# GpSimd's mid-block wait moved, a gate on the second image's loads, and nineteen buffers in the last phase

## The diff under test

GpSimd's wait ahead of the ninth gather of a block is on `psT_full[0]` (samples of the block four before turned) where it was on `psG_full[j]` (gram of the block six before ended); `psT_full` starts at 9 so that its values stay positive. The second image's load number 7 waits for the first image's last stores of values. In the last phase the pieces go through nineteen buffers where there were sixteen, the two `xr_mem` and `samp_mem` being the new ones; seven pieces are loaded ahead of the last image's sampling; and the loops over the images are unrolled.

```diff
+TURN_FULL = 9
+NB = 19
+IDLE = 7
@@ buffers
+        y_buf += [mem[:, :, :, :].rearrange("p c j n -> p (c j n)") for mem in xr_mem]
+        y_buf += [samp_mem[:, :, :, :].rearrange("p j r n -> p (j r n)")]
@@ sync: load_second(n)
+                    if n == EARLY:
+                        eng.wait_ge(v_st[1], PAIRS // 2 * 32 + 16)
                     eng.wait_ge(st0_used, len(AGAIN) if before is None else PAIRS + before + 1)
@@ sync: the end
+            def load_y(n):
+                b, j = divmod(n, NY)
+                eng.dma_start(y_buf[n % NB], x1_v[b, :, y_half[j], y_at[j]:y_at[j] + YB]).then_inc(y_ld[n % NB], 16)
...
+            image(B - 3, B - 2, B - 1, None)
+            eng.wait_ge(row_full[1][ROWS - 1], B * PAIRS + 1)
+            eng.wait_ge(st_used, (B - 2) * PAIRS + 1)
+            for j in range(2):
+                eng.wait_ge(v_st[j], B * (PAIRS // 2) * 32 + 16)
+                eng.wait_ge(x1_st[j], (PAIRS // 2) * 16 + 16)
+            for n in range(IDLE):
+                load_y(n)
+            image(B - 2, B - 1, None, None)
             for j in range(2):
                 eng.wait_ge(psG_full[j], B * PAIRS + GRAM_FULL)
                 eng.wait_ge(x1_st[j], B * (PAIRS // 2) * 16 + 16)
-                eng.wait_ge(v_st[j], B * (PAIRS // 2) * 32 + 16)
-            for j in range(NY):
-                eng.dma_start(y_buf[j], ...).then_inc(piece_ld[j], 16)
-            with eng.Fori(1, B) as b:
-                for j in range(NY):
-                    eng.wait_ge(y_st[j], b * 16)
-                    alone(eng)
-                    eng.dma_start(y_buf[j], ...).then_inc(piece_ld[j], 16)
+            for n in range(IDLE, NB):
+                load_y(n)
+            for n in range(NB, B * NY):
+                eng.wait_ge(y_st[n % NB], n // NB * 16)
+                load_y(n)
@@ gpsimd: gather, ahead of the ninth of a block
-                        eng.wait_ge(psG_full[j], b * PAIRS + i + GRAM_FULL - 2)
+                        eng.wait_ge(psT_full[0], b * (4 * PAIRS) + i * 4 + 2 * j + TURN_FULL - 8)
@@ tensor, vector and scalar: the last phase
-            with eng.Fori(0, B) as b:
+            for b in range(B):
```

More of the change, by code:

```diff
@@ L195, in deform_zca_kernel @@
         piece_ld = [sem(f"piece_ld{j}") for j in range(NY)]
+        y_ld = [*piece_ld, *(sem(f"y_ld{n}") for n in range(NY, NB))]
+        y_ld_from = [2 * 16 if n < NY else 0 for n in range(NB)]
         y_mm = sem("y_mm")
         y_add = sem("y_add")
-        y_st = [sem(f"y_st{j}") for j in range(NY)]
+        y_st = [sem(f"y_st{n}") for n in range(NB)]
         small = tsum[:, :, :].rearrange("p r n -> p (r n)")
@@ L351, in deform_zca_kernel @@
                   for p_n in patch for k in range(2)]
+        y_buf += [mem[:, :, :, :].rearrange("p c j n -> p (c j n)") for mem in xr_mem]
+        y_buf += [samp_mem[:, :, :, :].rearrange("p j r n -> p (j r n)")]
+        assert len(y_buf) == NB
         y_half = [j // (PIX // YB) for j in range(NY)]
@@ L452, in first_conv @@
                 load_a(0, 0, 0)
-            run(eng, image, first_conv)
+            def load_y(n):
+                b, j = divmod(n, NY)
+                eng.dma_start(y_buf[n % NB], x1_v[b, :, y_half[j], y_at[j]:y_at[j] + YB]).then_inc(y_ld[n % NB], 16)
+            image(None, None, None, 0)
+            first_conv()
+            image(None, None, 0, 1)
+            image(None, 0, 1, 2)
+            with eng.Fori(1, B - 2) as b:
+                image(b - 1, b, b + 1, b + 2)
+            image(B - 3, B - 2, B - 1, None)
[7 more added lines that the diff above has]
+            image(B - 2, B - 1, None, None)
             for j in range(2):
@@ L458, in _ @@
                 eng.wait_ge(x1_st[j], B * (PAIRS // 2) * 16 + 16)
-                eng.wait_ge(v_st[j], B * (PAIRS // 2) * 32 + 16)
-            for j in range(NY):
-                eng.dma_start(y_buf[j], x1_v[0, :, y_half[j], y_at[j]:y_at[j] + YB]).then_inc(piece_ld[j], 16)
-            with eng.Fori(1, B) as b:
-                for j in range(NY):
-                    eng.wait_ge(y_st[j], b * 16)
-                    alone(eng)
[L466 to L470, removed]
+            for n in range(IDLE, NB):
[3 more added lines that the diff above has]
+                load_y(n)
+            for n in range(NB):
+                eng.wait_ge(y_st[n], (B * NY - 1 - n) // NB * 16 + 16)
         @block.vector
@@ L926, in _ @@
                                        bz_sb[:, c:c + 1], ALU.mult, ALU.add))
-            with eng.Fori(0, B) as b:
+            for b in range(B):
                 eng.wait_ge(y_add, b * NY + Y_FREE)
                 for c in range(CC):
-                    eng.tensor_scalar(amap[:, c, :], pw[:, c, :], rs[:, c, bass.ds(b, 1)], None,
+                    eng.tensor_scalar(amap[:, c, :], pw[:, c, :], rs[:, c, b:b + 1], None,
                                       ALU.mult).then_inc(map_v, 1)
-                    eng.tensor_copy(cnow[:, c:c + 1], cst[:, c, bass.ds(b, 1)]).then_inc(map_v, 1)
+                    eng.tensor_copy(cnow[:, c:c + 1], cst[:, c, b:b + 1]).then_inc(map_v, 1)
                 eng.wait_ge(map_v, (b + 1) * (2 * CC))
-                alone(eng)
                 for j in range(NY):
@@ L939, in _ @@
                     for k in range(YB // 512):
-                        part = y_buf[j][:, k * 512:(k + 1) * 512]
+                        part = y_buf[(b * NY + j) % NB][:, k * 512:(k + 1) * 512]
                         ins = eng.scalar_tensor_tensor(part, y_bank[j % 2][k][:, :],
@@ L955, in _ @@
                 eng.sem_inc(free, SAMP_FREE)
+            for full in psT_full:
+                eng.sem_inc(full, TURN_FULL)
             eng.sem_inc(y_add, Y_FREE)
@@ L1256, in _ @@
             whiten_tensor(eng)
-            with eng.Fori(0, B) as b:
+            for b in range(B):
                 eng.wait_ge(map_v, (b + 1) * (2 * CC))
-                alone(eng)
                 for j in range(NY):
-                    eng.wait_ge(piece_ld[j], b * 16 + 48)
+                    n = b * NY + j
+                    eng.wait_ge(y_ld[n % NB], y_ld_from[n % NB] + n // NB * 16 + 16)
                     eng.wait_ge(y_add, b * NY + j - 1 + Y_FREE)
@@ L1265, in _ @@
                         mm = eng.matmul(y_bank[j % 2][k][:, :], amap[:, y_half[j], :],
-                                        y_buf[j][:, k * 512:(k + 1) * 512], start=True, stop=True)
+                                        y_buf[n % NB][:, k * 512:(k + 1) * 512], start=True, stop=True)
                     mm.then_inc(y_mm, 1)
@@ L1313, in samples_out @@
                 for h in range(CC):
-                    eng.wait_ge(psT_full[h], samples_turn(b, i, j) + 1)
+                    eng.wait_ge(psT_full[h], samples_turn(b, i, j) + TURN_FULL + 1)
                     eng.activation(sampT[:, h, :], psT[h][:, :], ACT.Copy).then_inc(psT_free[h], 1)
@@ L1331, in x1_out @@
                 for h in range(2):
-                    eng.wait_ge(psT_full[h], x1_turn(b, i, j) + 1)
+                    eng.wait_ge(psT_full[h], x1_turn(b, i, j) + TURN_FULL + 1)
                     eng.activation(x1T[:, 2 * h:2 * h + 2, :, 0:P].rearrange("p r c n -> p (r c) n"),
@@ L1399, in _ @@
             eng.activation(srt, tr, ACT.Sqrt).then_inc(wh_a, 1)
[L1401 to L1406, removed]
+            for n in range(B * NY):
+                b, j = divmod(n, NY)
+                eng.wait_ge(y_add, n + 1 + Y_FREE)
+                eng.dma_start(out_v[b, :, y_half[j], y_at[j]:y_at[j] + YB], y_buf[n % NB])\
+                   .then_inc(y_st[n % NB], 16)
 def kernel(x, L0_conv_offset_w, L0_conv_offset_b, L0_conv_mod_w, L0_conv_mod_b, L0_conv_kv_w,
```

## The program it belongs to

```python
# layer 0: deformable sampling on the group-normed x
h = gn(x)                                     # 32 groups, per image
off = conv3x3(h, offset_w) ; mod = 1 + tanh(conv3x3(h, mod_w))
v = conv1x1(h, kv_w)[:, C:]                   # 256 channels of values
s = bilinear(v, position + off) * mod         # 4 groups of channels, 4 corners each
x = x + conv1x1(s, out_w)
# layer 1: ZCA whitening over all images, in 16 groups of 16 channels
g = gn(x) ; cov = grouped_cov(g) + 1e-4 * I
x = x + (cov ** -0.5 @ (g - mean(g))) * weight + bias
```

## Where the time went without the edit

| what | value |
|---|---|
| median of three runs | 6084.97 us (6083.66 to 6087.77) |
| profiled execution, own time | 6087.83 us |
| its span | 6086.1 us |
| GpSimd busy | 3897.1 us, 64% |
| VectorE busy | 4890.5 us, 80% |
| TensorE busy | 4241.3 us, 70% |
| DMA, mean over the span | 263 GB/s |
| chain that ended last | GpSimd 64%, issue 21%, DMA 6%, PE 4%, DVE 3% |

### Its profile

How to read it: one execution, slowest core, us unless ns; L and a number is a source line. 1 busy time by engine, 2 the same in 40 slices (tenths; PEclk the granted TensorE clock), 3 DMA queues, 4 the chain that set the end, 5 groups by cost and what they waited for, 6 DMA issues and landing times.

```text
span 6086.1 us, 65522 instructions
## 1 busy us (share of the span) xinstructions
PE 4241.3 (70%) x16382; PEld 2665.2 (44%) x16382; DVE 4890.5 (80%) x12986; ACT 945.2 (16%) x1820; POOL 3897.1 (64%) x4120
## 2 busy tenths in 40 slices
PE   6677767777777777777767677777777554469876
PEld 3444445444444444444544444444444343344332
DVE  7898889888888889888988898888888665557654
ACT  1211111111111111111111111111111111100000
POOL 0177777777777777777777777777777777730000
PEclk9888989889888889888988898889998777779999
DMA  7888888888788778887878788787777554559999
GB/s 256 278 266 262 261 263 257 262 260 266 254 266 263 258 258 270 260 263 246 282 255 262 252 270 269 256 259 236 236 241 228 163 166 154 160 207 392 427 427 408
DMA packets 898763, 1600.70 MB, mean 263 GB/s; under 512 B 82864, under 2 KB 607792, under 8 KB 864816
## 3 DMA queue, kind: packets, MB, share of 16 engines
q0 software_dynamic: 196608, 537.13, 26.8%
q10 hardware_dynamic: 583472, 537.74, 25.8%
q1 hardware_dynamic: 118528, 524.32, 25.4%
HBM read 1061.99 MB, written 536.87 MB: 263 GB/s over the span
## 4 chain that ended last, share of the span: by engine, by line
POOL 64%; issue 21%; DMA 6%; PE 4%; DVE 3%; ACTq 1%; another core or an unknown queue 1%; POOLq 0%; SPq 0%; DVEq 0%; ACT 0%
POOL patch L1010 64%; DMA out_dram<-patch 4%; DMA patch<-x 1%; PE psT L1265 1%; ACTq L1404 1%; PE psO L1265 1%; DMA v<-vring 1%; PE psA L1265 1%; DMA patch<-x_dram 0%; DVE vring L566 0%; PE psA L1119 0%; PE psG L1265 0%; PE psI L1265 0%; PE psO L1119 0%
## 5 line engine op out<-in xcount | busy, mean ns | idle before, releaser
L1010 POOL DMA_INDIRECT patch<-v,index x4096 | 3887.9, 949 | 1503.5 <-issue 1503.5
L1119 PE MATMUL psA<-wB,xa_mem 128*128 128x364 f32 x3664 | 1395.4, 524 | 533.5 <-DVE taps L578 531.6
L686 DVE TENSOR_TENSOR patch<-patch,psI 128x384 f32<-128x384 f32 x2048 | 1035.8, 547 | 541.1 <-DMA patch<-v,index 519.8
L1119 PEld LDWEIGHTS psA<-wB,xa_mem 128*128 128x128 f32 x3664 | 728.8, 212 | 1095.5 <-DVE taps L578 731.4
L1179 PE MATMUL psG<-x1T 128*128 128x129 f32 x4096 | 689.2, 338 | 683.7 <-DVE gram L722 680.2
L1151 PE MATMUL psO<-sampT,wO_sb 128*128 128x512 f32 x2048 | 968.5, 617 | 1.6 <-ACT sampT L1315 0.8
L1179 PEld LDWEIGHTS psG<-x1T 128*128 128x128 f32 x4096 | 646.9, 248 | 712.4 <-DVE gram L722 395.1
L1298 ACT ACTIVATE vring<-vring 128x512 f32<-128x512 f32 x512 | 320.3, 626 | 2389.5 <-DVE vring L566 2389.5
L1151 PEld LDWEIGHTS psO<-sampT,wO_sb 128*128 128x128 f32 x2048 | 390.5, 201 | 399.2 <-issue 397.1
L1165 PE MATMUL psT<-ident,xr_mem 128*128 128x128 f32 x2048 | 308.8, 300 | 313.3 <-DVE xr_mem L713 310.6
L705 DVE TENSOR_TENSOR samp_mem<-patch,psI 128x256 f32<-128x256 f32 x1024 | 430.6, 421 | 60.4 <-DVE psI L701 6.8
(11 more groups left out here) (227 smaller groups left out, 2988.8 us busy)
## 6 DMA issues: line engine op xcount, KB each, us to landing
v<-vring ACTq DMA_DIRECT2D x256, 1024.0 KB, 10.2
xr_mem<-x_dram SPq DMA_DIRECT2D x130, 1024.0 KB, 6.6
x<-xr_mem ACTq DMA_DIRECT2D x128, 1024.0 KB
xa_mem<-x_dram SPq DMA_DIRECT2D x125, 1024.0 KB, 10.7
xs_mem<-x_dram SPq DMA_DIRECT2D x103, 1024.0 KB, 6.6
patch<-v,index POOLq DMA_INDIRECT x4096
patch<-x SPq DMA_DIRECT2D x64, 1024.0 KB, 12.8
out_dram<-patch ACTq DMA_DIRECT2D x64, 1024.0 KB, 49.4
```

What stands on the lines that cost most here:

```text
L686: eng.tensor_tensor(two, two, w4[:, 2 * v:2 * v + 2, 0:3].unsqueeze(3).to_broadcast([P, 2, 3, CG]), ALU.mult)
L1010: eng.indirect_dma_start(out=patch[n][:, t, :], out_offset=None, in_=v2_flat[k], in_offset=bass.IndirectOffsetOnAxis(ap=index[:, at:at + 1 ...
L1119: mm = eng.matmul(conv_bank[wide][r][:, 0:NA], row, wB[:, c, :], start=(c == 0), stop=(c == CC - 1))
```

## A guess before measuring

The prediction took GpSimd's 4,096 gathers of 949 ns to set the end before the last phase, and full DMA engines at 427 GB/s to bound that phase: 6,085 - 21 - 0 - 7 = 6,057 us, range 6,049 to 6,070 us.

## On the chip

Run time stayed within half a per cent, down by 0.46%.

The changed kernel takes 6057.47 us (median of 8 runs, 6053.48 to 6061.82), the kernel before 6084.67 us beside it (8 runs, 6081.54 to 6088.64). The ratio is 0.9954, with a 95% interval of 0.9944 to 0.9965: 27.2 us less, and the interval spans about 21 to 34 us. So a difference between two profiles can be some us off the difference of the medians.

The account below looks back on a forecast made before the run.

Parts of the forecast that it names:

- the gate: Start of the gathers: with nine loads held until the last store lands, first gather and whole chain start about 21 us earlier.
- the ring: Last phase: nineteen buffers filled ahead leave 109 loads in place of 112, 3 x 1.049 MB / 427 GB/s = 7 us less.
- The mid-block wait: Halfway through a gather block: moving GpSimd's wait to the turned samples brings 0 us, as idle time is bare issue, 305 ns.
- The loads, statistics and next convolution: Second image, after the gate: these come some 4 us later, which four patch buffers of 20 us each should hide.
- Unrolled loops: Last phase: the unrolled loops over the images should cost nothing behind full DMA engines.
- The strongest way to slower: Before the last gathers: seven early loads delay the residual's loads 38 us, GpSimd stalls as long, 6,095 us; slower 0.03.

## Afterwards

### Why the prediction was right, with two sizes off

**The main cause is the gate, the wait that holds nine loads of the second image back until the first image's last values are stored: the first gather of the kernel starts earlier, and everything after it up to the last phase is paced by the gathers.** The kernel before with the gate alone added took 20.2 us less (6078.39 us against 6098.54 us, ratio 0.9964, 0.9950 to 0.9977), three quarters of the whole gain of 27.2 us (6084.67 to 6057.47 us). The rest is the ring of nineteen buffers in the last phase: with the changes to that phase alone the kernel took 7.3 us less (6091.23 us against 6098.54 us, ratio 0.9987, 0.9978 to 0.9996). The mid-block wait alone moved nothing (1.0003, 0.9994 to 1.0012). 20.2 + 7.3 = 27.5 us, so the parts add up. Forecast were 21 us for the gate, 0 for the wait, 7 us for the ring and 6,057 us in all. That the total was met to within 1 us is in part luck: the intervals leave 14 to 30 us for the gate and 2 to 13 us for the last phase.

Point by point:

- *The mid-block wait brings nothing, since GpSimd's idle time between gathers is the bare 305 ns from issue to issue.* Right. That idle time, in all over 4,096 gathers and without what lies before the first, was 1247.7 us before, 1247.5 us with the new wait alone and 1247.4 us in the changed kernel. The new wait is also not needed as the gate's partner: the changed kernel with the old wait, on the gram, put back had a ratio of 0.9955 to the kernel before, the changed one 0.9954. In the changed kernel's first blocks the first gram ends at 370.2 us (a matmul group from 368.22 us on, 1.95 us long), and the old wait would have asked for it at about 380 us (ninth gather of block 6: 250.2 + 6.5 x 20.0 us).
- *The first gather waits for the first image's last store of values; that took 27.2 us to land behind nine loads of the next image, and without them it starts about 21 us earlier.* The mechanism is right: that store now lands in 5.1 us, and the longest landing of the last stores fell from 27.2 to 8.7 us. The five profiles with the gate have the first gather at 246.3 to 250.2 us, the three without it at 268.1 to 270.7 us; the means, 249.1 and 269.5 us, differ by 20.4 us. The profiles of before and after by themselves show only 17.9 us (268.1 to 250.2 us): the store was in by 245.4 us, when the gated load was issued, but the first gather came 4.7 us later, where with the gate alone it came about 1 us after. The two instructions in the changed kernel (start us, us, instruction):

```profile
245.43 0.37 SPq L435 DMA_DIRECT2D xa_mem<-x_dram  x1
250.15 1.10 POOL L1037 DMA_INDIRECT patch<-v,index  x1 [237.68 <-issue]
```

The DMA view has a sign of what holds it. An 8 KB packet on the queue of instructions, q14, stands at 248.1 us, 2 us ahead of the first gather. In six of the eight profiles such a packet stands about 2 us ahead of the first gather; in the kernel before (packet at 268.9 us, gather at 268.1 us) and with the gate alone (250.4 and 246.3 us) it comes after it, and these two have the gather about 1 us behind the store. So in the six the first gather seems to have waited for its instructions. This is read from the times and wasn't tried. Like beside like, the gate moved the first gather by 21.8 us (268.1 to 246.3 us), the 21 us of the prediction, and the changed kernel lost some 4 us of that here.

- *The loads, statistics and next convolution come some 4 us later, hidden by four patch buffers.* The size was wrong and the claim held. The statistics' last step ended at 281.2 us in place of 271.8 us, 9.5 us later, and VectorE's first weighing of gathered patches began at 306.2 us in place of 296.1 us. The first held load was counted into the statistics 5.1 us later (250.9 for 245.8 us), about as forecast. The other 4.4 us are the step that failed, which took the loads as if they had the DMA engines to themselves: the gathers now run beside them, and VectorE got a load every 3.7 us where it had got one every 2.9 us. GpSimd did not notice: its fifth block, which begins at 250.2 + 80 = 330 us, needs the first one sampled, and that was done by 318.1 us.
- *Three pieces more on chip before the last phase save 3 x 1.049 MB / 427 GB/s = 7 us.* Right by that term, small as a whole. From the first store of the phase to the end the kernel took 599.5 us before, 598.2 us changed but with sixteen buffers and 590.6 us changed: 7.6 us for the three pieces, against 7.4 us by the sum. That the deeper ring made the rest of the phase faster is ruled out by its rate, 427 GB/s with either. The phase as a whole shrank by 10.5 us (609.1 to 598.6 us). The rest is 1.3 us of unrolling and early loads (0.9 us against the mean of the other two profiles with sixteen buffers and loops over the images), and 1.6 us from the first matmul to the first store, below. The timings can't tell 7 from 10 us: for the last phase alone the interval runs from 2 to 13 us, and between the changed kernel with sixteen buffers and with nineteen but no piece loaded early it was 8.4 us.
- *Unrolled loops cost nothing behind full DMA engines.* Right: with sixteen buffers and unrolled loops the phase took 607.7 us, with sixteen and loops over the images 608.2 to 609.1 us.
- *The strongest way to slower, the seven early loads holding up the residual's loads until GpSimd stalls, 38 us.* It did not come. DMA rose to 364 GB/s from 4720 to 4740 us and GpSimd was busy 15.12 us in those 20 us, as in every such stretch. The early loads were also not a gain: with none of them ahead the phase took 598.9 us, and the kernel 26.2 us less than the one before.

Windows of the changed kernel around the early loads, which were issued from 4724 us on:

```profile
4700.00:4720.00 20.00, 11.89 (x48) 8.86 (x49) 18.80 (x59) 4.62 (x9) 15.13 (x17) 0.72 0.58 178
4720.00:4740.00 20.00, 12.91 (x45) 7.79 (x44) 11.60 (x27) 2.28 (x4) 15.12 (x17) 0.68 0.98 364
4740.00:4760.00 20.00, 7.46 (x42) 6.41 (x41) 14.49 (x43) 1.63 (x4) 15.12 (x17) 0.74 0.82 310
```

The columns are the busy time of PE, PEld, DVE, ACT and POOL, the clock, DMA share and GB/s. The GB/s double, the DMA share goes from 0.58 to 0.98, and the busy time of POOL, that is of GpSimd, does not move.

### What to carry to other kernels

Where one engine paces a long stretch without a gap, look at what starts it: 20 us gained before its first instruction are 20 us at the end, while a wait inside the stretch that never shows as idle time was worth nothing in either form. A transfer that opens the critical stretch should not share the DMA engines with a burst that nobody needs yet, above all when its own packets are small and the burst's are large. In a phase bound by DMA, bytes moved into an idle stretch ahead of it come back at the phase's full rate, and here it only mattered that they were all in before the phase began.

### What the runs showed of the hardware

- In the kernel before, two hardware DMA queues with work got the same number of packets, 562 each in 6 us, whatever the packets' size: 3.9 KB packets moved 2.17 MB while 0.5 KB packets moved 0.29 MB. The same 1 MiB store in small packets took 27.2 us beside loads and 5.1 us in the changed kernel, without them.
- The mixed loads and stores of the last phase ran at 427 GB/s for nearly all of its 600 us. The Trainium skill has 425 GB/s for a 16 MB load in "DMA: Bandwidth & Descriptors", section "Bandwidth"; the trace agrees with that figure, here with half of the traffic being stores.
- The pace of GpSimd's gathers varies between executions with no wait in it: the median was 946 or 947 ns in seven profiles and 949 ns in one, and over 4,096 gathers that one was busy 10.3 us longer than the changed kernel's. Why is open. This is as large as the smaller of the two gains here, and one profile beside another would have misled.
- From the last phase's first matmul to its first store, the four profiles with nineteen buffers took 7.9 to 8.1 us and the four with sixteen 9.0 to 9.6 us. In the first group only the first four matmuls ran slowly (3.4 to 3.5 us for four, where four at the full clock, further on in the same rows, take 1.9 us), in the second the next four did too (2.6 to 3.1 us). Matmuls of the first piece, of the changed kernel (start us, us, instruction):

```profile
5453.37 3.48 PE L1292 MATMUL psO<-xa_mem,mean_bc 128*128 128x512 f32 x4 [1.29 <-DVE biasB L959]
5456.68 1.88 PE L1292 MATMUL psA<-xa_mem,mean_bc 128*128 128x512 f32 x4
```

and of the same kernel with sixteen buffers:

```profile
5454.28 3.78 PE L1290 MATMUL psO<-xa_mem,mean_bc 128*128 128x512 f32 x4 [1.29 <-DVE biasB L957]
5457.85 3.11 PE L1290 MATMUL psA<-xa_mem,mean_bc 128*128 128x512 f32 x4
```

The granted clock over the first 10 us was 0.84 to 0.86 of 2.4 GHz against 0.70 to 0.75, so the stretch at 1.2 GHz was shorter. Over the last 12 us or so ahead of the phase it was 0.98 to 0.99 against 0.80 to 0.96, while TensorE was busy 6.8 to 7.0 us of them against 5.8 to 7.0 us. Why it goes with the number of buffers is open; the DMA engines were idle or nearly so just ahead of the phase in both groups, save in the kernel with no piece loaded early.
